# Mask matmuls in 32-row strips, projections split straight from the bank, two output products in fp32

### What is the reference?

```python
x = x + softmax((LN(x) @ Wq) K0^T) * scale @ V0 @ Wo + bo       # attention 1
h = LN(x); q, k, v = split(h @ qkv_w + qkv_b)
attn = q k^T * HD ** -0.5
attn = where(causal, -inf, attn); attn = where(tgt_mask, -inf, attn)
x = x + softmax(attn) @ v @ proj_w + proj_b                     # attention 2
q = LN(x) @ q_w + q_b; k = enc @ k_w + k_b; v = enc @ v_w + v_b
attn = where(enc_mask, -inf, q k^T * HD ** -0.5)
x = x + softmax(attn) @ v @ out_w + out_b                       # attention 3
x = x + gelu(LN(x) @ mlp1_w + mlp1_b) @ mlp2_w + mlp2_b
```

### What was edited?

- Before, the mask went into each of a unit's four score banks by one 128x128 bf16 identity matmul with 512 columns; the causal mask was merged into it, or, for the turned scores, was such a matmul itself. Now the key mask goes in by one matmul on 32 rows for each bank, each bank on its own row strip, and the causal mask of attention 2 by 16 further matmuls on 32 rows with 128 columns (four column blocks in four banks) for the scores and for the turned scores. Attention 3 has no causal matmuls.
- Before, ScalarE copied queries and keys from the bank to SBUF, then VectorE split the queries and GpSimd the keys by head parity. Now VectorE writes the split queries from the bank (four instructions) and ScalarE the split keys (four), and the keys and queries of attention 2 have banks of their own.
- The output product of a unit was three fp32r matmuls for each of two tiles, behind a ScalarE copy and a VectorE subtraction that made the parts. Now it is one fp32 matmul for each tile, on the scaled output as it stands; its weights are loaded unsplit.
- The masks of a turn are two VectorE instructions where they were five.
- The steps of all engines' `turn` lists and the bank table are in a new order, and constants are built before the loop (`pick`, `tri`, `lead`, 23 more VectorE steps; the parameter DMAs wait for the longer GpSimd list).

```diff
@@ TensorE
+            def causal_blocks(name, u, turned):
+                for c in range(4):
+                    for s in range(4):
+                        r = slice(32 * s, 32 * s + 32)
+                        nc.tensor.matmul(heads(name, 4 * u + s)[:, :, 32 * c:32 * c + 32], pick[r, turned, c],
+                                         tri[r, turned:turned + 1].to_broadcast([32, 4, 32]),
+                                         start=(turned == 1 and c == 0), stop=False)
 def scores(i, u, mode):
                 for s in range(4):
-                    nc.tensor.matmul(heads("s", 4 * u + s), identb[:], mask_add[:, att, b:b + 1, :].to_broadcast([P, 4, T]),
+                    r = slice(32 * s, 32 * s + 32)
+                    nc.tensor.matmul(heads("s", 4 * u + s), lead[r], mask_add[r, att, b:b + 1, :].to_broadcast([32, 4, T]),
                                      start=True, stop=False)
+                if att == 0:
+                    causal_blocks("s", u, 0)
 def scores_turned(i, u, mode):
                 if att == 0:
-                    for s in range(4):
-                        nc.tensor.matmul(heads("sT", 4 * u + s), identb[:], causalT[:, None, :].to_broadcast([P, 4, T]),
-                                         start=True, stop=False)
+                    causal_blocks("sT", u, 1)
 def attended(i, u, mode):
-                pe.wait_ge(S["ol"], at("ol", i, u + 1))
-                product(bank("pr", u)[:, 0:D], a_tiles((o1T_h, o1T_l), T1, 0, T),
-                        w_tiles("mid", T1, MIDCOL["ou" if u >= 2 else "pr"], D)).then_inc(S["pr"], 1)
+                pe.wait_ge(S["mu"], at("mu", i, u + 1))
+                for t in range(T1):
+                    m = nc.tensor.matmul(bank("pr", u)[:, 0:D], recT[:, u % 2, t * T:(t + 1) * T], wpo[:, u // 2, t, :],
+                                         start=(t == 0), stop=(t == T1 - 1))
+                m.then_inc(S["pr"], 1)
@@ ScalarE (keep_queries and outT_high are gone)
             def keep_keys1(i, b):
-                for t in range(T1):
-                    k = nc.scalar.activation(k_tmp[:, t, b * T:(b + 1) * T], bank("qk", b)[:, (T1 + t) * T:(T1 + t + 1) * T],
-                                             ACT.Identity, bias=folded("qk", T1 + t))
+                for p in range(2):
+                    for t in range(T1):
+                        k = nc.scalar.activation(k1[:, p, t, b * T:(b + 1) * T], bank("k1", b)[:, t * T:(t + 1) * T], ACT.Identity,
+                                                 scale=halves[:, p:p + 1], bias=half_bias[:, 1, t, p:p + 1])
@@ VectorE (outT_low is gone)
             def split_queries(i, u):
                 for p in range(2):
-                    q = nc.vector.tensor_scalar(q1[:, u % 2, p], qf[:], halves[:, p:p + 1], None, ALU.mult)
+                    for t in range(T1):
+                        q = nc.vector.tensor_scalar(q1[:, u % 2, p, t, :], src[:, t * T:(t + 1) * T], halves_q[:, p:p + 1],
+                                                    half_bias[:, 2 * (u // 2), t, p:p + 1], ALU.mult, ALU.add)
@@ GpSimd (split_keys1 and split_keys2 are gone)
```

More of the change, by code:

```diff
@@ L21 @@
 EPS = 1e-5
-MASKED = -3.0e38
-MASKED_TURNED = -1.5e38
+MASKED = -1.0e38
+MASKED_TURNED = -1.6e38
 PER_A = dict(
@@ L96, in decoder_kernel @@
         wq2 = sb("wq2", [P, KT, D])
+        wpo = sb("wpo", [P, 2, T1, D])
         MIDCOL = {n: D * i for i, (n, _) in enumerate(MID)}
         ident = sb("ident", [P, P])
-        identb = sb("identb", [P, P], BF16)
-        causal = sb("causal", [P, P], BF16)
-        causalT = sb("causalT", [P, P], BF16)
+        pick = sb("pick", [P, 2, 4, P], BF16)
+        tri = sb("tri", [P, 2, 32], BF16)
+        lead = sb("lead", [P, P], BF16)
         blocks = sb("blocks", [P, 8])
@@ L174, in decoder_kernel @@
             spread_rows = sb("spread_rows", [P, 2, T1, P], stack=stack)
+            tri_f = sb("tri_f", [P, 2, 4, 32], stack=stack)
+            edge = sb("edge", [P, 2], stack=stack)
+            not_edge = sb("not_edge", [P, 2], stack=stack)
+            whole_row = sb("whole_row", [P, 2], stack=stack)
+            inner = sb("inner", [P, 2, 32], stack=stack)
+            place = sb("place", [P, 32], stack=stack)
         with ExitStack() as stack:
@@ new lines, in decoder_kernel @@
+        use("s", 1, 5, "nmax", 2, "B")
+        use("s", 2, 2, "nmax", 3, "B")
+        use("s", 3, 6, "nmax", 4, "B")
+        use("k0", 0, 3, "k0_done", 1, "A")
+        use("q1", 1, 1, "q_split", 2, "B")
+        use("k0", 1, 7, "k0_done", 2, "A")
+        use("v1", 1, 5, "v1_done", 2, "B")
+        use("x0T", 0, 3, "x0_lo", 1, "A")
+        use("mT", 0, 7, "aug", 1, "B")
+        use("v0", 0, 2, "v0_done", 1, "A")
+        use("s", 4, 5, "nmax", 5, "B")
+        use("s", 5, 6, "nmax", 6, "B")
@@ new lines, in decoder_kernel @@
+        use("s", 6, 4, "nmax", 7, "B")
+        use("s", 7, 0, "nmax", 8, "B")
+        use("sT", 0, 7, "ex", 1, "B")
+        use("sT", 1, 3, "ex", 2, "B")
+        use("sT", 2, 1, "ex", 3, "B")
+        use("sT", 3, 2, "ex", 4, "B")
+        use("q0", 0, 5, "q0_done", 1, "A")
+        use("q0", 1, 7, "q0_done", 2, "A")
+        use("mT", 1, 1, "aug", 2, "B")
+        use("sm", 0, 2, "iv", 1, "B")
+        use("pv", 0, 0, "mu", 1, "B")
+        use("sT", 4, 7, "ex", 5, "B")
+        use("sT", 5, 1, "ex", 6, "B")
@@ new lines, in decoder_kernel @@
+        use("sT", 6, 6, "ex", 7, "B")
+        use("sT", 7, 4, "ex", 8, "B")
+        use("s0", 0, 5, "exp0", 1, "A")
+        use("s0", 1, 2, "exp0", 2, "A")
+        use("pr", 0, 3, "res", 1, "B")
+        use("s0", 2, 0, "exp0", 3, "A")
+        use("s0", 3, 1, "exp0", 4, "A")
+        use("k0", 2, 7, "k0_done", 3, "A")
+        use("sm", 1, 3, "iv", 2, "B")
+        use("pv", 1, 4, "mu", 2, "B")
+        use("v0", 1, 5, "v0_done", 2, "A")
+        use("xT", 2, 6, "hT", 3, "B")
+        use("k0", 3, 7, "k0_done", 4, "A")
@@ new lines, in decoder_kernel @@
+        use("q2", 0, 0, "q_split", 3, "B")
+        use("pt0", 0, 6, "pts0", 1, "A")
+        use("pr", 1, 5, "res", 2, "B")
+        use("pt0", 1, 4, "pts0", 2, "A")
+        use("s", 8, 3, "nmax", 9, "B")
+        use("s", 9, 2, "nmax", 10, "B")
+        use("s", 10, 7, "nmax", 11, "B")
+        use("s", 11, 6, "nmax", 12, "B")
+        use("pv0", 0, 5, "ol0", 1, "A")
+        use("q0", 2, 1, "q0_done", 3, "A")
+        use("xT", 3, 0, "hT", 4, "B")
+        use("pv0", 1, 4, "ol0", 2, "A")
+        use("q2", 1, 3, "q_split", 4, "B")
@@ new lines, in decoder_kernel @@
+        use("pt0", 2, 2, "pts0", 3, "A")
+        use("q0", 3, 7, "q0_done", 4, "A")
+        use("mT", 2, 1, "aug", 3, "B")
+        use("s", 12, 6, "nmax", 13, "B")
+        use("s", 13, 2, "nmax", 14, "B")
+        use("s", 14, 3, "nmax", 15, "B")
+        use("s", 15, 0, "nmax", 16, "B")
+        use("sT", 8, 4, "ex", 9, "B")
+        use("sT", 9, 5, "ex", 10, "B")
+        use("sT", 10, 1, "ex", 11, "B")
+        use("sT", 11, 7, "ex", 12, "B")
+        use("s0", 4, 4, "exp0", 5, "A")
+        use("s0", 5, 6, "exp0", 6, "A")
@@ L302, in decoder_kernel @@
+        use("pt0", 3, 3, "pts0", 4, "A")
+        use("mT", 3, 0, "aug", 4, "B")
+        use("sm", 2, 5, "iv", 3, "B")
+        use("pv", 2, 7, "mu", 3, "B")
+        use("sT", 12, 2, "ex", 13, "B")
+        use("sT", 13, 3, "ex", 14, "B")
+        use("sT", 14, 0, "ex", 15, "B")
+        use("sT", 15, 1, "ex", 16, "B")
+        use("w0", 0, 4, "res0", 2, "A")
+        use("pv0", 2, 2, "ol0", 3, "A")
+        use("s0", 6, 6, "exp0", 7, "A")
         use("s0", 7, 5, "exp0", 8, "A")
-        use("pr", 2, 6, "res", 3, "B")
@@ L326, in decoder_kernel @@
+        use("pr", 3, 3, "res", 4, "B")
+        use("pt0", 4, 2, "pts0", 5, "A")
+        use("v0", 3, 0, "v0_done", 4, "A")
+        use("pt0", 5, 3, "pts0", 6, "A")
+        use("xT", 4, 6, "h3_lo", 1, "B")
+        use("xT", 5, 1, "h3_lo", 2, "B")
+        use("pv0", 4, 0, "ol0", 5, "A")
+        use("pv0", 5, 2, "ol0", 6, "A")
+        use("pt0", 6, 6, "pts0", 7, "A")
+        use("up", 0, 1, "gelu", 2, "B")
+        use("up", 1, 5, "gelu", 4, "B")
+        use("up", 2, 2, "gelu", 6, "B")
         use("pv0", 6, 7, "ol0", 7, "A")
+        use("up", 3, 1, "gelu", 8, "B")
@@ L424, in _ @@
             sp.dma_start(wq2[:], a["L1_xattn_q_w"].rearrange("(k p) n -> p k n", p=P)).then_inc(S["raw_loaded"], 16)
+            for n, name in enumerate(("L1_xattn_proj_w", "L1_xattn_out_w")):
+                sp.dma_start(wpo[:, n], a[name].rearrange("(k p) n -> p k n", p=P)).then_inc(S["wpo_loaded"], 16)
             load_masks(0)
@@ L443, in _ @@
             nc.gpsimd.memset(ident[:], 0.0).then_inc(S["consts_built"], 1)
-            nc.gpsimd.memset(causal[:], 0.0).then_inc(S["consts_built"], 1)
-            nc.gpsimd.memset(causalT[:], 0.0).then_inc(S["consts_built"], 1)
+            nc.gpsimd.memset(tri_f[:], 0.0).then_inc(S["consts_built"], 1)
             nc.gpsimd.memset(blocks[:], 1.0).then_inc(S["consts_built"], 1)
@@ L466, in _ @@
```

(107 more changed lines are left out.)

445 lines of the change are left out of this document (140 added, 305 removed).

### What does the profiler show before the change?

One profiled execution on the slowest core, in us unless ns is written; L12 is line 12 of the kernel. 1 busy time (PEld: TensorE's weight loads), 2 busy tenths in 40 slices (PEclk: granted clock), 3 DMA queues, 4 the chain that ended last, 5 costly groups with the idle time before them and its releaser, 6 DMA issues.

```text
span 1525.0 us, 45658 instructions
## 1 busy us (share of the span) xinstructions
PE 1418.9 (93%) x17339; PEld 1210.7 (79%) x17339; DVE 1031.2 (68%) x2389; ACT 781.3 (51%) x1882; POOL 383.5 (25%) x564
## 2 busy tenths in 40 slices
PE   1689999999999999999999999999999999999966
PEld 1667888978888797878888787888888888888845
DVE  3336867677686767677676767768676776858654
ACT  3054646556464644646464555636455464646422
POOL 3012231322323232232223113222312322232300
PEclk9899999999999999999999999999999999999998
DMA  8100000000000000000000000000000000000000
GB/s 221 30 15 17 2 16 10 9 17 2 24 2 23 4 9 17 2 25 2 23 3 9 17 5 21 2 24 2 9 18 9 17 2 24 2 10 2 9 2 8
DMA packets 41704, 25.26 MB, mean 17 GB/s; under 512 B 24221, under 2 KB 40129, under 8 KB 41537
## 3 DMA queue, kind: packets, MB, share of 16 engines
q1 hardware_dynamic: 40928, 22.04, 5.4%
q0 software_dynamic: 608, 0.54, 0.2%
HBM read 18.38 MB, written 4.19 MB: 15 GB/s over the span
## 4 chain that ended last, share of the span: by engine, by line
issue 63%; POOL 20%; PE 11%; DVE 2%; DMA 1%; ACT 1%; POOLq 1%; SPq 0%; DVEq 0%; ACTq 0%
POOL probs L489 7%; PE bank L1244 3%; POOL rstd_t L495 3%; POOL xres L507 3%; POOL k L514 2%; POOL k L522 1%; POOL xres L485 1%; PE bank L1662 1%; POOL rstd_t L477 1%; PE bank L1466 1%; PE bank L1264 1%; PE bank L1384 1%; DMA brow<-in_L_xattn_mlp_b_dram 1%; PE bank L1426 1%; DMA wq<-in_L_xattn_q_w_dram 1%
## 5 line engine op out<-in xcount | busy, mean ns | idle before, releaser
L489 POOL TENSOR_TENSOR probs<-probs,rec 128x512 f32<-128x512 f32 x128 | 133.1, 1040 | 370.3 <-DVE rec L868 369.1
L495 POOL TENSOR_TENSOR rstd_t<-vare,minus_half 128x1 f32<-128x1 f32 x96 | 54.1, 564 | 663.9 <-DVE vare L832 663.9
L939 DVE TENSOR_REDUCE nmax_t<-bank 128x4 f32<-128x512 f32 x256 | 161.8, 685 | 87.3 <-PE bank L1426 85.1
L676 ACT ACTIVATE pts<-bank,key_add 128x512 f32<-128x512 f32 x256 | 154.9, 688 | 73.6 <-PE bank L1456 73.6
L619 ACT ACTIVATE probs<-bank,nmax_t 128x128 f32<-128x128 f32 x512 | 146.4, 383 | 16.1 <-DVE nmax_t L861 16.1
L954 DVE RECIPROCAL recT<-bank 128x256 f32<-128x256 f32 x64 | 112.5, 1757 | 30.9 <-PE bank L1466 29.7
L627 ACT ACTIVATE pts_t<-bank 128x512 f32<-128x512 f32 x128 | 76.8, 600 | 61.5 <-PE bank L1333 60.1
L861 DVE TENSOR_REDUCE nmax_t<-bank 128x4 f32<-128x512 f32 x128 | 86.2, 685 | 21.1 <-PE bank L1324 21.1
L866 DVE TENSOR_REDUCE sum<-probs 128x4 f32<-128x512 f32 x128 | 86.8, 678 | 19.6 <-ACT probs L619 19.6
L593 ACT ACTIVATE k<-bank 128x512 f32<-128x512 f32 x64 | 38.2, 597 | 103.9 <-PE bank L1264 103.4
L987 DVE CAST g_hi<-g_f 128x512 fp32r<-128x512 f32 x64 | 32.9, 514 | 79.1 <-PE bank L1244 53.6
(11 more groups left out here) (205 smaller groups left out, 4265.3 us busy)
## 6 DMA issues: line engine op xcount, KB each, us to landing
x_in<-in_x_dram SPq DMA_DIRECT2D x16, 256.0 KB, 3.5
out_dram<-xres SPq DMA_DIRECT2D x32, 128.0 KB, 1.7
c_in<-in_ctx_dram SPq DMA_DIRECT2D x16, 192.0 KB, 3.1
stage<-in_L_xattn_mlp_w_dram SPq DMA_DIRECT2D x2, 1024.0 KB, 6.5
c_in<-in_ctx_dram SPq DMA_DIRECT2D x16, 64.0 KB, 3.2
stage<-in_L_xattn_Wq_dram SPq DMA_DIRECT2D x1, 1024.0 KB, 15.5
stage<-in_L_xattn_Wo_dram SPq DMA_DIRECT2D x8, 128.0 KB, 13.3
m_in<-in_mask_BxS_bf_dram SPq DMA_DIRECT2D x64, 16.0 KB, 6.2
```

Source lines behind the costliest of these rows:

```text
L489: nc.gpsimd.tensor_tensor(probs0[:, g % 3], probs0[:, g % 3], rec0[:, g % 4, :].unsqueeze(2).to_broadcast([P, 4, T]), ALU.mult) \
L495: nc.gpsimd.tensor_tensor(rstd_t[:, b:b + 1], vare[:, b:b + 1], minus_half[:, b:b + 1], ALU.pow) \
L676: nc.scalar.activation(pts[:, s].rearrange("p h q -> p (h q)"), bank("sT", 4 * u + s)[:], ACT.Exp, bias=key_add[:, u // 2, u % 2:u % 2 + 1 ...
L939: nc.vector.tensor_reduce(nmax_t[:, :, s, :, 0], bank("s", 4 * u + s)[:].rearrange("p (t r k) -> p t r k", t=T1, r=2), AX, ALU.max, negate ...
```

### What were the times without the change?

| | kernel before |
|---|---|
| median of three runs | 1524.73 us |
| the profiled execution: its time, its span | 1526.72 us, 1525.0 us |
| TensorE matmul busy | 1418.9 us (93%), 17339 records |
| VectorE busy | 1031.2 us (68%) |
| ScalarE busy | 781.3 us (51%) |
| GpSimd busy | 383.5 us (25%) |
| mean granted TensorE clock | 0.989 |

### Faster or slower?

Run time went down by 4.6%.

The changed kernel takes 1453.84 us (median of four runs, 1453.24 to 1458.27), the kernel before 1524.06 us beside it. The ratio is 0.9542, with a 95% interval of 0.9518 to 0.9566: 70 us faster. The prediction was 1489 us, with a range from 1466 to 1511 us: the right side, and only half of the gain.

What follows compares the result with a forecast made beforehand. TensorE, busy 87.83 of 90 us in steady turns, was taken as the bound. From 1525 us: 36 off for strips, 3 added for output products, 5 off for shorter paths, 2 added for constants, giving 1489 us, range 1466 to 1511.

Steps and rivals of the forecast that it cites:

- the mask matmuls on row strips: Six mask blocks a turn, 5.8 us on the whole array, get cheaper on 32-row strips: 36 us saved in 16 turns.
- the price of the small causal matmuls: Causal mask of attention 2, scores and turned scores: 16 matmuls at 37 ns each, 0.6 us.
- The key masks: Four key-mask matmuls on row strips before scores: 0.28 us, from 0.96 / 4 = 0.24 us and its start.
- the estimate of 2.2 us a turn: Mask matmuls in a turn: 2 x 0.08 + 2 x 0.68 + 2 x 0.36 us saved by the strips.
- the sum of small terms for the rest: Beyond the strips: 3 us for output products, 5 us gained by shorter paths, 2 us for constants.
- the fp32 products: Output product: two fp32 matmuls cost 0.86 us against 0.82 in fp32r parts; 64 of them add 3 us.
- the shorter paths: Path through the division and the splits: some 5 us gained, in the last turn and small remaining gaps.
- That only TensorE's list counts: Steady turns: work taken from ScalarE, VectorE and GpSimd is off TensorE's path, except in the last turn.
- The other side: The 16 small matmuls don't overlap, about 0.1 us each: 27 us more in all, 1552 us; slower given 0.04.
- The constants before the loop: More constants built before the loop may cost 2 us, mostly hidden behind the weight loads.

### Why was the prediction half right?

**The main cause, the mask matmuls on row strips.** This was called right. On the whole array a block of four took 0.96 us, and a turn had six. On 32-row strips four key-mask matmuls take 0.22 us side by side, and the 16 causal ones 0.22 us, so that a turn has 1.80 us of mask matmuls where it had 5.77. The strips alone, put into the kernel before, gave 1481.8 us, 44 us less; taken out of the changed kernel, they cost 49 us (1502.4 against 1453.8). That is 44 to 49 of the 70 us. TensorE is the bound, busy for 87.8 of 90 us in steady turns, and its list got shorter. The Trainium skill, "TensorEngine Tiling (Array Packing)", Key Properties, says that different tiles can load weights and multiply in parallel; the trace agrees, with four 512-column matmuls in 0.22 us on strips and 0.96 us on the whole array.

**What was missed.** The prediction was 36 us from the strips and nothing, in sum, from the rest: 1489 us. Measured were 1453.8 us: 44 to 49 us from the strips and 21 to 26 us from the rest. So 8 to 13 us of the 35 that it missed lie in the strips' price, and the larger part in what it put at nothing.

**The step that failed first: the price of the small causal matmuls.** The prediction took 37 ns a record from the score matmuls on strips (32 fp32 records in 1.17 us, the duration; from start to start they take 1.10 us, 34 ns each), and so 0.6 us for 16 causal bf16 records of the same 128 columns. They take 14 ns each, 0.22 us. Both are 32 rows by 128 columns on four strips; they differ in type, so 37 ns was the price of an fp32 record here and no floor for a matmul. The key masks were estimated at 0.28 us and took 0.22. Together the estimate of 2.2 us a turn should have been 3.97: 64 us in 16 turns instead of 36. Of the 64, 44 to 49 reached the time. Where the strips stood alone in the old lists, idle time rose by 0.93 us a turn, with a new wait of 0.6 us in each turn for VectorE's part of attention 1's input. In the new lists, idle time that no semaphore explains is 0.41 us a turn longer with the strips than without.

**The step that failed second: the sum of small terms for the rest.** The prediction gave the fp32 products a cost of 3 us and the shorter paths a gain of 5 us, mostly in the last turn. On TensorE the products cost more than said, 3.85 us a turn against 3.07, which is 12 us and not 3: they take 0.86 to 0.87 us before a whole-array matmul but 1.06 us before one on 64 rows or 32 columns of it, as two of the four in a turn are. The row that the price was read from was of the first sort. The Trainium skill, "TensorEngine Tiling (Array Packing)", Key Properties, says that a change of tiling mode drains TensorE; the trace agrees, with this 0.2 us. Still the products are worth 18 us where they stand: with them back in parts the changed kernel took 1471.8 us, since TensorE then waited 1.11 and 0.45 us in each turn for the parts and 0.64 us for exponentials that came later. With whole-array masks the same step cost 35 us (1537.5 against 1502.4). Without the straight splits of queries and keys the changed kernel took 1476.6 us, 23 us more; of these, 7 are TensorE's wait for keys from GpSimd (0.49 us a turn), and 15 are idle time that no semaphore explains (0.97 us a turn more). So the shorter path of queries and keys is shown for a third of the 23 us at most. That only TensorE's list counts, since it is 98% busy, was wrong in one way: the waits for the parts entered the sum in full, at the same size whether TensorE's list was 4 us a turn longer or not. The gain of 5 us, "mostly in the last turn", was too small as well: the last turn gave 3.8 us, and the stretch before the loop 6.8.

**What was left out: the lists.** The prediction counted the new order of the engines' lists and the new banks as nothing. The same parts in the old lists, with queries and keys sharing a bank, took 1518.9 us, 65 us more than in the new ones. Of the 4.1 us that a turn is longer, 2.0 are idle time (1.1 of them unexplained), and 2.1 are longer blocks, in part because TensorE changes the shape of its array 41 times a turn instead of 36. The 6.8 us before the loop go with the lists or banks alone: with all parts in the old lists the first turn began at 121.5 us, as before. In the old lists each of the two further parts came with a longer time: strips 1481.8 us, with the fp32 products 1499.6 us, with the straight splits as well 1518.9 us; but 13 of the first 18 us and about half of the next 19 are unexplained idle time. And the new lists didn't suit the old parts: with masks and products undone the kernel took 1537.5 us, 11 us over the kernel before. So the 21 to 26 us beyond the strips belong to products, splits, banks and lists together, and can't be shared out among them; the 18 and the 23 us hold only beside the others. The old parts in the new lists, with nothing else changed, were not run, and neither were the new lists with the bank shared.

**The other side** (16 small matmuls one after the other, 0.1 us each) didn't come: they run side by side, at 14 ns.

**The constants before the loop** were to cost 2 us. With the strips alone, and so with these constants, the first loop turn began at 121.2 us, before at 121.4: they cost nothing.

### What carries over to other kernels?

A mask matmul that fills banks for matmuls on row strips should use the strips itself: price it by columns and type from a record of the same type, not from the pitch of another type. When a kernel's lists are ordered by hand around its waits, try a part and an order together before judging either: here the fp32 output products brought 18 us in the new order, and in the old one the kernel was 18 us slower with them. Before you call such a difference a part's worth, take out the idle time that no semaphore explains; it was 13 of the second 18 us. When you read a block's price from a row, look at what part of the array the block behind it uses.

### What did the hardware show that was not expected?

TensorE stalled without any semaphore to explain it ("issue" in the trace) in the turns of some kernels and not of others. There was an idle gap at each of the loop's 14 jumps back in the four kernels with 18107 weight-load records (the changed one, strips and fp32 products in the old lists, all parts in the old lists, the old paths in the new lists), and none in the six with 17211, 17339 (two), 18235 (two) or 19131. Its size was 0.2 to 0.95 us, and up to 1.89 us with all parts in the old lists. In those four kernels unexplained idle time was 0.63 to 1.72 us a turn, in the six 0.13 to 0.34.

The trace shows what goes with these gaps: the DMA packets that bring instructions, 16 KB each, some 10 or 11 a turn. In the six kernels without the gap such a packet started 0.1 to 1.0 us before the new turn's first matmul. In the four with it the last one had started 2.7 to 3.2 us before, and the next came only after that matmul. Inside the turns of all ten kernels there are 33 unexplained gaps of over 0.5 us, and 32 of them end 2.2 to 2.6 us after such a packet started; a moment picked at random would be so placed in some 6% of cases. One of them, with the old paths in the new lists, from the timeline, and the instruction queue from 740.2 to 741.2 us:

```profile
742.97 0.27 PE L1506 MATMUL bank<-q,k 32*128 32x128 f32 x1 [2.71 <-issue]
...
q8 instruction: 1, 0.02, 5.8%
```

So the larger stalls go with the fetching of instructions, and of two kernels with nearly the same work one can have them and the other not. This is a coincidence in time over ten kernels; no run moved the instruction stream and left the work as it was, so the cause isn't shown. With each causal block issued twice in the changed kernel, 14.6 us of matmuls more, the gap at the jump back was gone and the time moved by only 1.3 us. Likewise a part of what the fp32 products and the straight splits seem to cost in the old lists, and of what the straight splits seem to bring in the new ones, may not be their own.
